# Twenty-five matmuls of zeros at nine places of TensorE's order, in a cross-attention and expert kernel

## Chip, cores and metric

The kernel runs on all eight cores of one Trainium2 chip. Each core takes eight of the 64 sequences and computes them alone; nothing passes between the cores. The metric is the device time in microseconds of the slowest core. Of TensorE's clock the profile gives the share that the throttle granted: 1.00 is 2.4 GHz, 0.50 is 1.2 GHz.

## What is computed

The reference, cut to what matters (64 sequences of 64 rows of 128 numbers, 16 heads of 8, 8 experts):

```
x = x + xattn(layernorm(x), ctx)
x = x + ffn(layernorm(x))

def xattn(q, k):                      # mask is all ones
    qh, kh, vh = heads(q @ w_q), heads(k @ w_k), heads(k @ w_v)
    ph = heads(positions @ w_p)
    ac = (qh + b_u) . kh              # content scores
    bd = left_shift((qh + b_v) . ph)  # position scores, each row moved by its index
    attn = softmax(where(mask, (ac + bd) / sqrt(8), -inf))
    return (attn @ vh) @ w_o

def ffn(x):                           # the expert with the largest gate
    e = argmax(softmax(x @ Wg + bg))
    return gelu(x @ W1[e] + b1[e]) @ W2[e] + b2[e]
```

All inputs and outputs are float32.

## The kernel before, in words

A core's 512 rows are four tiles of 128 rows (two sequences each). A tile's attention is done in two units of eight heads, so there are eight units, 0 to 7. The order of work on each engine is written out by hand: PE_ORDER (line 39) for TensorE, DVE_ORDER for VectorE, ACT_ORDER for ScalarE, POOL_ORDER for GpSimd and SP_ORDER for the queue that stores and loads. Each engine walks through its list in that order, and semaphores hold an item back until its inputs are there. An item of TensorE that waits holds all that follow it.

What the items around the change do:

- `warm` (line 458): fourteen bf16 matmuls of 128x512 from a tile of zeros, as the first work of TensorE.
- `G n` (line 496): position scores of tile n, four products into two PSUM banks. VectorE copies them out with a mask (`gm`, line 376), SyncE stores each unit to DRAM (line 218) and reads it back with each row moved by its index (line 226). That gives the tile `bd` of the unit.
- `S n` (lines 500 to 520): content scores of tile n, units 2n and 2n+1. Two mask products (line 510) come first, one into each of two PSUM banks; the first waits until VectorE has read the bank of unit 2n-2, the second until it has read that of unit 2n-1 (both through `top_s`, line 506). Then four products of queries and keys (line 517).
- `add u` (line 393, VectorE): adds `bd` of unit u to the scores and takes the row maxima, eight pieces a unit. It waits for the transfer that brings `bd`. GpSimd then takes the maxima off (`sub`, line 286) and ScalarE does the exponential (`exp`, line 328).
- `T u` (line 529): four transposes of the exponentials of unit u, into bank 2 or 3; ScalarE copies them out (`pT`, line 331).
- `PV n` (lines 543 and 549): row sums and weighted values of tile n, which need both copies of the tile. VectorE inverts the sums and scales (`rden`, `att`), and `proj n` (line 555) applies the output weights.
- After `S 3` come the gates, expert matrices (`U`, line 583; `Y`, line 603) and the bias rows (`pick`, line 591) of the four tiles, mixed with what is left of attention.

Bank 7 of PSUM holds the key product early on (line 478). ScalarE reads it in eight copies (`kblk`, line 314), and the first `U` writes it again much later.

Of the kernel before, what the change touches and what calls it, by code (L numbers as in the profile page):

```python
# [13 lines left out]
B, T, D = 64, 64, 128  # L14
# [5 lines left out]
HU = H // 2  # L20
# [17 lines left out]
UNITS = [(0, 1), (1, 2), (2, 3), (3, 4), (4, 5), (5, 6), (6, 7), (7, 8)]  # L38
PE_ORDER = [
# [5 lines left out]
    ("pick", 3), ("gate", 2), ("U", 4), ("Y", 2), ("ohT", 2), ("U", 5), ("x2T", 3), ("pick", 4), ("pick", 5),  # L45
# [39 lines left out]
def xattn_moe_kernel(nc, x, front, posn, kin, late, mask, b12_in, w1_in, w2_in, out):  # L85
# [6 lines left out]
    with ctx:  # L92
        def sb(name, shape, dt=F32):
            return ctx.enter_context(nc.sbuf_tensor(name, shape, dt))
# [48 lines left out]
        kblk = sb("kblk", [128, NB, HU, T])  # L143
# [17 lines left out]
        x2T = sb("x2T", [128, NT, 128])  # L161
# [7 lines left out]
        warm = sb("warm", [128, 128], BF16)  # L169
        warm_act = sb("warm_act", [128, 1])  # L170

        ps = ctx.enter_context(nc.psum_tensor("ps", [128, 8, 512], F32))
# [24 lines left out]
        S = {n: ctx.enter_context(nc.semaphore("s_" + n)) for n in names}  # L197
# [245 lines left out]
        def _(pe):  # L443
# [3 lines left out]
            for what, n in PE_ORDER:  # L447
# [8 lines left out]
                if what == "warm":  # L456
                    for _ in range(n):
                        pe.matmul(warm_ps, warm[:], warm[:].unsqueeze(1).broadcast_to([128, 4, 128]), start=True, stop=True)  # L458
                elif what == "xT":
                    pe.wait_ge(S["xn"], 2 * (n + 1))  # L460
                    pe.wait_ge(S["front"], 16)
# [17 lines left out]
                elif what == "v":  # L479
# [3 lines left out]
                    for b in range(NB):  # L483
                        for h2 in range(2):
                            last = pe.matmul(val_ps[64 * h2:64 * h2 + 64, b, :, :], ctxT[:, b * T:(b + 1) * T],
                                             wv.rearrange("k (pr h2 d) -> k pr h2 d", h2=2, d=DK)[:, :, h2, :],
                                             start=True, stop=True)
# [43 lines left out]
                elif what == "PV":  # L531
# [9 lines left out]
                    for hh in range(2):  # L541
                        for q in range(PAIRS):
                            pe.matmul(den_ps[rows[q], :], ones[:, hh, :], probT[:, 2 * n + hh, q, :],  # L543
                                      start=(hh == 0), stop=(hh == 1))
                    for bp in range(2):
                        for hh in range(2):
                            for q in range(PAIRS):
# [3 lines left out]
                                                 start=(hh == 0), stop=(hh == 1))  # L551
# [17 lines left out]
                elif what == "U":  # L569
# [11 lines left out]
                    for e in range(4):  # L581
                        at = (4 * half + e) * D
                        pe.matmul(hid_ps[u][:, 128 * e:128 * e + 128], w1[:, at:at + D], x2T[:, t, :],  # L583
                                  start=(e == 0), stop=False, skip_group_check=True)
                elif what == "pick":
# [4 lines left out]
                    for e in range(4):  # L590
                        last = pe.matmul(hid_ps[u][:, 128 * e:128 * e + 128], pick[:, 4 * half + e, :], ohT[:, t, :],  # L591
                                         start=False, stop=True, skip_group_check=True)
# [80 lines left out]
```

## Time and profile before

| What | Value |
|---|---|
| Time, median of 3 runs | 68.4 us (67.79 to 68.92) |
| Time of the profiled execution | 66.67 us |
| Span of its slowest core (core 3) | 64.9 us |
| Spans of all eight cores | 62.1 to 64.9 us |
| Mean granted TensorE clock of the cores | 0.945 to 1.000 |
| TensorE matmuls busy, core 3 | 53.5 us, 534 instructions |
| VectorE / ScalarE / GpSimd busy, core 3 | 32.9 / 26.4 / 23.5 us |

The span goes from the first to the last instruction of one core. The profiled execution took 1.8 us more than the span of its slowest core, and 1.7 us less than the median of the runs. A TensorE product of float32 operands shows as two instructions. TensorE's busy time counts modelled ends of pipelined matmuls, so starts of successive instructions say more than durations.

### The profile page before, as it was taken

The page shows a single profiled execution, that of the slowest core. Times are in us where ns is not written, and L with a number is a line of the kernel's source. Part 1 is how long each engine was busy: PE and PEld are TensorE (multiplying, and loading weights), DVE is VectorE, ACT ScalarE, POOL GpSimd, SP SyncE. Part 2 cuts the span into 40 slices and gives each one's busy share as a digit, 9 for nine tenths or more (in the row PEclk, how much of TensorE's full clock was granted, in tenths as well). Part 3 has the DMA queues.
Part 4 walks back from the last instruction along what each step waited for, and adds up shares of the span by engine and source line. Part 5 has one row for each costly group of instructions (what it writes and reads, how often), then busy time and mean ns, then how long its engine had stood idle before and what let it go on. Part 6 is the DMA issues. An engine that isn't in the chain of part 4 may idle for free.

```text
span 64.9 us, 1541 instructions; the slowest of 8 cores (62.1 to 64.9 us)
## 1 busy us (share of the span) xinstructions
PE 53.5 (83%) x534; PEld 37.0 (57%) x534; DVE 32.9 (51%) x204; ACT 26.4 (41%) x49; POOL 23.5 (36%) x37
## 2 busy tenths in 40 slices
PE   3999699835982099599859779999999999999950
PEld 1333543611210019371625569989999999999940
DVE  0053655972680867716896988448365440410110
ACT  0900259699202133730463396049441615204300
POOL 6933498889606061650096614301200200000000
PEclk9999999999999975556999999999999999999999
DMA  0598995745978887784600000000000001010011
GB/s 0 148 231 241 262 328 208 276 187 177 178 190 241 307 173 228 190 298 128 165 0 0 10 10 0 0 0 10 0 0 0 0 18 32 0 40 0 11 29 40
DMA packets 4951, 7.07 MB, mean 109 GB/s; under 512 B 752, under 2 KB 2512, under 8 KB 4944
## 3 DMA queue, kind: packets, MB, share of 16 engines
q1 hardware_dynamic: 4656, 6.71, 36.5%
q10 hardware_dynamic: 288, 0.27, 1.4%
q8 instruction: 4, 0.07, 0.4%
q14 instruction: 3, 0.02, 0.1%
HBM read 4.55 MB, written 2.42 MB: 108 GB/s over the span
## 4 chain that ended last, share of the span: by engine, by line
PE 66%; DMA 12%; DVE 9%; ACT 3%; SPq 3%; issue 2%; POOL 2%; DVEq 0%; POOLq 0%
PE ps L583 12%; PE ps L603 12%; PE ps L458 9%; DMA bd<-shifted_rows 7%; DVE sc L393 7%; PE ps L517 6%; DMA shifted_rows<-g_sb 5%; PE ps L529 5%; PE ps L543 3%; PE ps L591 3%; PE ps L549 3%; SPq L226 3%; PE ps L510 2%; PE ps L563 2%; PE ps L496 2%
## 5 line engine op out<-in xcount | busy, mean ns | idle before, releaser
L286 POOL TENSOR_TENSOR sc<-sc,top_s 128x512 f32<-128x512 f32 x8 | 8.3, 1042 | 13.4 <-DVE top_s L393 13.3
L393 DVE CUSTOM_DVE_ANT_0 sc<-ps,bd 128x64 f32<-128x64 f32 x64 | 9.9, 219 | 4.3 <-PE ps L517 2.1
L583 PE MATMUL ps<-x2T,w 128*128 128x128 f32 x64 | 8.8, 283 | 0.0
L328 ACT ACTIVATE sc<-sc 128x512 f32<-128x512 f32 x8 | 5.0, 630 | 9.2 <-POOL sc L286 9.2
L603 PE MATMUL ps<-w,hm 128*128 128x128 f32 x64 | 8.6, 280 | 0.0
L603 PEld LDWEIGHTS ps<-w,hm 128*128 128x128 f32 x64 | 7.8, 192 | 0.0
L583 PEld LDWEIGHTS ps<-x2T,w 128*128 128x128 f32 x64 | 7.7, 191 | 0.2
L331 ACT ACTIVATE probT<-ps 128x512 f32<-128x512 f32 x8 | 4.8, 596 | 5.3 <-PE ps L529 5.1
L458 PE MATMUL ps<-warm 128*128 128x512 bf16 x14 | 5.9, 615 | 1.0 <-POOL warm L234 1.0
L291 POOL TENSOR_TENSOR rstd<-vare,mhalf 128x1 f32<-128x1 f32 x4 | 2.2, 550 | 10.7 <-DVE vare L415 10.7
L376 DVE TENSOR_TENSOR g_sb<-ps,po 128x512 f32<-128x512 f32 x8 | 5.1, 685 | 1.5 <-PE ps L496 1.5
L510 PE MATMUL ps<-mask_neg,query_of 64*128 64x512 bf16 x8 | 2.5, 436 | 4.0 <-DVE top_s L393 3.9
L529 PEld LDWEIGHTS ps<-fr,sc 128*128 128x128 f32 x32 | 4.2, 161 | 2.8 <-issue 2.3
L529 PE MATMUL ps<-fr,sc 128*128 128x128 f32 x32 | 5.6, 317 | 0.2 <-ACT sc L328 0.2
L397 DVE RECIPROCAL rden<-ps 128x128 f32<-128x128 f32 x4 | 3.8, 956 | 3.7 <-PE ps L549 3.7
L341 ACT ACTIVATE hm<-ps 128x512 f32<-128x512 f32 x8 | 4.6, 596 | 2.4 <-PE ps L591 2.4
L440 DVE TENSOR_TENSOR y<-ps,x 128x128 f32<-128x128 f32 x4 | 1.2, 290 | 8.3 <-PE ps L605 8.3
L393 DVE DVE_READ_ACCUMULATOR2_ANT top_s<- 128x1 f32 x64 | 5.2, 82 | 0.0
L517 PE MATMUL ps<-kblk,qu 64*64 64x512 f32 x32 | 5.2, 722 | 0.0
L314 ACT ACTIVATE kblk<-ps,fr 128x512 f32<-128x512 f32 x8 | 5.0, 694 | 0.4 <-PE ps L478 0.4
L496 PE MATMUL ps<-pblk,qv 64*128 64x512 f32 x16 | 4.2, 628 | 0.8 <-ACT qv L310 0.8
L458 PEld LDWEIGHTS ps<-warm 128*128 128x128 bf16 x14 | 1.9, 145 | 4.3 <-issue 3.3
(82 smaller groups left out, 74.8 us busy)
## 6 DMA issues: line engine op xcount, KB each, us to landing
shifted_rows<-g_sb SPq DMA_DIRECT2D x8, 264.0 KB, 3.7
bd<-shifted_rows SPq DMA_DIRECT2D x16, 128.0 KB, 3.5
w<-in_w SPq DMA_DIRECT2D x2, 512.0 KB, 8.9
k_in<-in_kin SPq DMA_DIRECT2D x1, 320.0 KB, 5.4
x_ln<-in_x SPq DMA_DIRECT2D x2, 128.0 KB, 3.5
x_in<-in_x SPq DMA_DIRECT2D x1, 256.0 KB, 7.8
out<-y SPq DMA_DIRECT2D x4, 64.0 KB, 1.6
lt<-in_late SPq DMA_DIRECT2D x1, 176.0 KB, 5.3
```

The source lines that it names most:

```text
L286: pool.tensor_tensor(sc[:, u, :, :], sc[:, u, :, :], top_s[:, u, :].unsqueeze(2).broadcast_to([128, HU, T]), ALU.subtract)\
L314: act.activation(kblk[:, :, n, :], k_ps.rearrange("p (b j) -> p b j", b=NB), ACT.Copy, scale=head_of[:, n:n + 1]).then_inc(S["kblk"], 1)
L328: act.activation(sc[:, u, :, :], sc[:, u, :, :], ACT.Exp, scale=SCALE).then_inc(S["prob"], 1)
L331: act.activation(probT[:, u, :, :], turn_ps[u % 2].rearrange("p (q t) -> p q t", q=4), ACT.Copy)\
L376: dve.tensor_tensor(g_sb[:, u, 0:W].rearrange("p (h c) -> p h c", h=HU), g_ps[u].rearrange("p (h c) -> p h c", h=HU), reach.unsqueeze(1).b ...
L393: dve.tensor_tensor_reduce(sc[:, u, h, :], score_ps[u % 2][:, at], bd[:, u, at], 1.0, -3.0e38, ALU.add, ALU.max, top_s[:, u, h:h + 1]).the ...
L458: pe.matmul(warm_ps, warm[:], warm[:].unsqueeze(1).broadcast_to([128, 4, 128]), start=True, stop=True)
L496: pe.matmul(g_ps[2 * n + hh], qv[rows, 128 * n:128 * n + 128], pblk[rows, :, :].rearrange("p h c -> p (h c)"), start=True, stop=True)\
L517: last = pe.matmul(score_ps[hh][64 * bp:64 * bp + 64, :], qu[rows, T * b:T * b + T], kblk[rows, b, :, :].rearrange("p h j -> p (h j)"), st ...
L529: last = pe.transpose(turn_ps[u % 2][:, 128 * q:128 * q + 128], flat[:, 128 * q:128 * q + 128], ident)
L583: pe.matmul(hid_ps[u][:, 128 * e:128 * e + 128], w1[:, at:at + D], x2T[:, t, :], start=(e == 0), stop=False, skip_group_check=True)
L603: last = pe.matmul(y_ps[t], hm[:, t, e, :], w2[:, e * D:(e + 1) * D], start=(e == 0), stop=False)
```

## The change

In PE_ORDER nine items named `fill` are put in, from the place behind `S 0` to the place ahead of `S 3`. A `fill n` runs n bf16 matmuls of 128x512 from the tile of zeros that `warm` uses, into PSUM bank 7, behind a wait for all eight `kblk` copies. The counts are 3, 2, 4, 4, 2, 2, 3, 3 and 2, together 25. Nothing else differs: no other item moves against another on any engine.

```diff
--- before.py
+++ after.py
@@ -38,8 +38,9 @@
 UNITS = [(0, 1), (1, 2), (2, 3), (3, 4), (4, 5), (5, 6), (6, 7), (7, 8)]
 PE_ORDER = [
     ("warm", 14), ("pos", 0), ("xT", 0), ("q", 0), ("k", 0), ("G", 0), ("G", 1), ("v", 0), ("xT", 1), ("q", 1),
-    ("G", 2), ("S", 0), ("G", 3), ("S", 1), ("T", 0), ("T", 1), ("PV", 0), ("S", 2), ("T", 2), ("proj", 0),
-    ("T", 3), ("S", 3), ("PV", 1), ("T", 4), ("T", 5), ("x2T", 0), ("T", 6), ("gate", 0), ("proj", 1), ("U", 0),
+    ("G", 2), ("S", 0), ("fill", 3), ("G", 3), ("fill", 2), ("S", 1), ("fill", 4), ("T", 0), ("fill", 4), ("T", 1),
+    ("fill", 2), ("PV", 0), ("fill", 2), ("S", 2), ("fill", 3), ("T", 2), ("proj", 0), ("fill", 3), ("T", 3),
+    ("fill", 2), ("S", 3), ("PV", 1), ("T", 4), ("T", 5), ("x2T", 0), ("T", 6), ("gate", 0), ("proj", 1), ("U", 0),
     ("PV", 2), ("U", 1), ("ohT", 0), ("T", 7), ("x2T", 1), ("pick", 0), ("proj", 2), ("gate", 1), ("U", 2),
     ("PV", 3), ("pick", 1), ("U", 3), ("ohT", 1), ("Y", 0), ("proj", 3), ("Y", 1), ("x2T", 2), ("pick", 2),
     ("pick", 3), ("gate", 2), ("U", 4), ("Y", 2), ("ohT", 2), ("U", 5), ("x2T", 3), ("pick", 4), ("pick", 5),
@@ -456,6 +457,10 @@
                 if what == "warm":
                     for _ in range(n):
                         pe.matmul(warm_ps, warm[:], warm[:].unsqueeze(1).broadcast_to([128, 4, 128]), start=True, stop=True)
+                elif what == "fill":
+                    pe.wait_ge(S["kblk"], HU)
+                    for _ in range(n):
+                        pe.matmul(ps[:, 7, :], warm[:], warm[:].unsqueeze(1).broadcast_to([128, 4, 128]), start=True, stop=True)
                 elif what == "xT":
                     pe.wait_ge(S["xn"], 2 * (n + 1))
                     pe.wait_ge(S["front"], 16)
```

## Rows read from the trace of the kernel before

**Rows 1.** Cores view: span and mean granted TensorE clock of three cores.

```profile
core 2: 63.9 us, clock 0.946
core 3: 64.9 us, clock 0.945
core 4: 62.9 us, clock 0.973
```

**Rows 2.** Page, part 2 (core 3): busy tenths of TensorE and its granted clock, 40 slices.

```profile
PE   3999699835982099599859779999999999999950
...
PEclk9999999999999975556999999999999999999999
```

**Rows 3.** Chain that ended last, core 3, by time: start us, us, what.

```profile
16.35 4.53 DMA bd<-shifted_rows
```

**Rows 4.** Timeline of TensorE, core 3, 19 to 34 us: start us, us, instructions, idle before.

```profile
19.66 0.37 PE L510 MATMUL ps<-mask_neg,query_of 64*128 64x512 bf16 x1 [0.40 <-DVE top_s L393]
22.68 0.39 PE L510 MATMUL ps<-mask_neg,query_of 64*128 64x512 bf16 x1 [2.65 <-DVE top_s L393]
...
24.36 1.97 PE L529 MATMUL ps<-fr,sc 128*128 128x128 f32 x8
27.02 1.08 PE L543 MATMUL ps<-probT,lt 128*32 128x128 f32 x16 [0.69 <-ACT probT L331]
...
29.42 1.57 PE L517 MATMUL ps<-kblk,qu 64*64 64x512 f32 x8
...
32.42 0.37 PE L510 MATMUL ps<-mask_neg,query_of 64*128 64x512 bf16 x1 [0.19 <-DVE top_s L393]
33.49 0.39 PE L510 MATMUL ps<-mask_neg,query_of 64*128 64x512 bf16 x1 [0.70 <-DVE top_s L393]
```

**Rows 5.** Windows of core 3: us, busy time by engine, granted clock (PEclk), DMA.

```profile
23.60:30.40 6.80, 6.11 (x74) 3.60 (x66) 3.96 (x35) 2.98 (x5) 2.23 (x3) 0.50 0.77 219
```

**Rows 6.** Windows of core 2, the same columns.

```profile
22.80:26.10 3.30, 3.19 (x13) 1.15 (x14) 1.89 (x13) 0.63 (x1) 1.04 (x1) 0.50 0.80 219
```

**Rows 7.** Timeline of TensorE, core 2, 22 to 29 us.

```profile
22.91 0.60 PE L510 MATMUL ps<-mask_neg,query_of 64*128 64x512 bf16 x1 [1.95 <-DVE top_s L393]
...
27.59 0.64 PE L543 MATMUL ps<-probT,lt 128*32 128x128 f32 x16 [0.74 <-ACT probT L331]
...
28.61 0.39 PE L510 MATMUL ps<-mask_neg,query_of 64*128 64x512 bf16 x2
28.93 1.09 PE L517 MATMUL ps<-kblk,qu 64*64 64x512 f32 x8
```

**Rows 8.** Timeline of TensorE, core 4, 20 to 29 us.

```profile
22.62 0.39 PE L510 MATMUL ps<-mask_neg,query_of 64*128 64x512 bf16 x1 [2.20 <-DVE top_s L393]
...
23.96 1.10 PE L529 MATMUL ps<-fr,sc 128*128 128x128 f32 x8
25.79 0.65 PE L543 MATMUL ps<-probT,lt 128*32 128x128 f32 x16 [0.73 <-ACT probT L331]
...
26.82 0.39 PE L510 MATMUL ps<-mask_neg,query_of 64*128 64x512 bf16 x1
27.66 0.39 PE L510 MATMUL ps<-mask_neg,query_of 64*128 64x512 bf16 x1 [0.46 <-DVE top_s L393]
27.97 1.09 PE L517 MATMUL ps<-kblk,qu 64*64 64x512 f32 x8
```

**Rows 9.** Timeline of TensorE, core 4: pairs of opening matmuls of zeros, four narrow stretches.

```profile
3.52 1.00 PE L458 MATMUL ps<-warm 128*128 128x512 bf16 x2
...
3.94 0.79 PE L458 MATMUL ps<-warm 128*128 128x512 bf16 x2
...
4.35 0.60 PE L458 MATMUL ps<-warm 128*128 128x512 bf16 x2
...
5.21 0.59 PE L458 MATMUL ps<-warm 128*128 128x512 bf16 x2
```

**Rows 10.** Line 458 on core 4, 4.4 to 6 us: duration min/median/max ns, starts.

```profile
L458 PEld LDWEIGHTS ps<-warm x5: 98/98/98, 4.4 to 5.2; 128*128 128x128 bf16 x5
```

## Prediction, made before the changed kernel was run

> **What bounds the kernel now.** I read the cores first, because the metric is the slowest one: core 3 ends last at 64.9 us, core 2 at 63.9, core 4 at 62.9 [rows 1]. Then the page's slices: TensorE is full from about 39 us to the end, and its granted clock is down in the 15th to 19th slice, 22.7 to 30.8 us [rows 2]. So the tail is TensorE's own work at 2.4 GHz, and whatever moves `S 3` moves the end by as much. The question is what sets the start of `S 3`. On core 3 the chain of waits shows it: the transfer of the shifted rows takes 4.53 us up to 20.88 [rows 3], `add 1` can only then run, and the second mask product of `S 1` starts at 22.68 after TensorE stood 2.65 us [rows 4]. From there to `S 2` TensorE itself is the chain. `T 0` and `T 1` follow `S 1` at 24.36 without a pause, `PV 0` follows at 27.02 after 0.69 us for ScalarE's copy, and the products of `S 2` start at 29.42. Between `S 2` and `S 3` there are two pauses, 0.19 and 0.70 us, for VectorE's `add 4` and `add 5` [rows 4].
>
> The windows give the exact stretch of the low clock: 0.50 from 23.6 to 30.4 on core 3 [rows 5], 0.50 from 22.8 to 26.1 on core 2 [rows 6]. Both begin behind the pause inside `S 1`, which was 2.65 and 1.95 us [rows 4, 7]. Core 4 paused 2.20 us there and kept 2.4 GHz: its eight transposes took 1.10 us against 1.97 on core 3 [rows 4, 8]. So a pause there makes the fall possible, not certain. The price of the fall is seen by comparing core 3 with core 4. From the second mask of `S 1` to the products of `S 2` it took 29.42 - 22.68 = 6.74 us on core 3. On core 4 it is 27.97 - 22.62 = 5.35, with 0.46 of waiting in it.
>
> **The change part by part.** It removes nothing. It adds 25 matmuls with a weight load each, to the one engine that is the chain.
>
> *One zero.* The opening zeros of core 4 are the same instruction. They start at 3.52 and 3.94, so 0.42 us apart, and later at 4.35 and 5.21 with four steps between them, so 0.215 apart [rows 9]. That is the same work at 1.2 and at 2.4 GHz, and zeros alone brought the clock up. I take 0.215 us, or 0.42 where the clock is low. The nine waits for `kblk` were met long before; an `S` has the same wait already, so nothing is added (below 0.05 us each, by the gaps between any two items that follow without a pause). Bank 7 is free from the `kblk` copies to the first `U`.
>
> *Weight loads.* Each zero brings a load of 98 ns [rows 10], and the starts 0.215 us apart leave it beside the matmul before. The Trainium skill, "TensorE: Matmul & The Clock Gate", section "The mechanism" (Part 3), says that a weight load overlaps a running matmul only where the row groups differ; here they do not, and by that rule a zero would cost 0.313 us, an estimate that adds 1.8 us to the end through the 18 zeros counted below. The same page, section "Back-to-back issue gap", gives about 131 ns a matmul in a sustained stream of 512 columns, by which the same 18 would cost 1.5 us less. The rows fit neither, and I stay with 0.215.
>
> *The first two places* (3 behind `S 0`, 2 ahead of `S 1`): 5 x 0.215 = 1.08 us later at the first mask of `S 1`. On core 3 that goes from 19.66, less the 0.40 waited there, to 20.34. The second mask is released at 22.68 as before, by the transfer. `G 3` is 0.65 later, but VectorE reads it only behind `add 1`. Cost 0; the cover is the pause of 2.65 (2.20, 1.95). On a core where that pause were under 0.7 us some of the 1.08 would show.
>
> *4 ahead of `T 0`, 4 ahead of `T 1`, 2 ahead of `PV 0`.* No row shows a pause ahead of `T 0` or `T 1`, so 8 x 0.215 = 1.72 us are on the path. The two ahead of `PV 0` (0.43) lie in the 0.69 to 0.74 us that TensorE waits for ScalarE's copy of `T 1`. Behind the delayed `T 1` stand that copy, `exp 2` and `exp 3` on ScalarE, none of them last.
>
> *2 ahead of `S 2`*: 0.43 on the path. From the start of `PV 0` to the products of `S 2` it is then 1.03 (26.82 - 25.79) + 0.43 + 0.32 for two masks side by side (28.93 - 28.61) = 1.78 us [rows 7, 8].
>
> *3 ahead of `T 2`, 3 ahead of `T 3`, 2 ahead of `S 3`*: 1.72 us. TensorE had waits of 0.19 and 0.70 there, and the two masks, which ran one behind the other, now run side by side and give back 0.37. That leaves 1.72 - 0.19 - 0.70 - 0.37 = +0.46.
>
> So 18 zeros are on the path or eat its pauses. Now three replays, at 2.4 GHz if nothing else is said:
>
> - *Core 4 (no low stretch to win back).* `PV 0` goes from 25.79 to 27.51, `S 2` to 27.51 + 1.78 = 29.29 against 27.97, +1.32. Its second mask was released at 27.66, so that is no longer late. With +0.46: **+1.8**, end 64.7.
> - *Core 2 (one low stretch).* `T 0` comes 1.34 behind the second mask (23.96 - 22.62 on core 4), at 24.25. `PV 0` comes 1.83 (25.79 - 23.96) + 1.72 behind that, at 27.80 against 27.59. `S 2` is at 29.58 against 28.93. +0.65 + 0.46 = **+1.1**, end 65.0.
> - *Core 3 (low throughout).* The same at full clock: `T 0` 24.02, `PV 0` 27.57, `S 2` 29.35 against 29.42; its products take 1.09 for 1.57, -0.48; with +0.46 this is **-0.1**, end 64.8. With the clock still down up to `T 0`: four zeros at 0.42 from 24.36 to 26.04, half of the 1.97 of transposes to 27.03, then 0.86 + 0.55 + 0.73 to `PV 0` at 29.17 and `S 2` at 30.95. That is +1.53 - 0.48 + 0.46 = **+1.5**, end 66.4.
>
> In this execution the slowest core thus ends between 65.0 and 66.4, +0.1 to +1.5. In others, another type of core ends last. I take core 2's +1.1, the middle of the three types. Against the profiled execution's 66.67 us (span 64.9 and 1.8 around it) this is 67.8; the runs' median is 1.7 above that execution, so I set it on 68.4: **69.5 us**, 1.6% more.
>
> **The rivals.**
>
> *A. The clock still falls behind the transfer's pause, and zeros run at 0.42.* The zeros ahead of `S 1` shorten the pause only from its front: on core 3 it is still 22.68 - 20.71 = 2.0 us, and core 2 fell after 1.95. For: nothing is put between the two masks, where the pause lies. Against: core 4 paused 2.20 and did not fall. Price on core 3: +1.5 with the low stretch up to `T 0`. If it lasts through `S 2` as it did before, ten zeros cost 0.205 more each and the low clock gives nothing back: 10 x 0.42 + 0.46 = +4.7. Nearest to what is seen is the first, since dense work follows; I take +1.5 to +3, so 69.9 to 71.4. It decides where `T 0` starts at the low clock on the core that ends last.
>
> *B. Faster: timed runs lose more to the clock than the profiled one.* They are 1.7 us longer. If cores like core 3 end last in most of them, with a second mask as late and a low stretch that reaches into `PV 1`, zeros that prevent it give back more than they cost. Full clock gave back 1.6 of core 3's 6.8 us (+1.5 against -0.1); a stretch half as long again gives some 0.8 more: -0.1 - 0.8 = -0.9, and -2 where two such add up. 66.4 to 67.5. Against: no core of the profiled execution shows it.
>
> *C. The transfers set `S 3`.* Where `add 5` waits for its rows so long that the second pause ahead of `S 3` is 2.0 us instead of 0.70, of core 4's +1.8 there remain 1.8 - 1.3 = +0.5, 68.9.
>
> *D. The zeros' weight loads are not hidden.* Where a load of 98 ns starts only when the matmul before it is through, 18 of them add 1.8 to the forecast: 71.3. The starts in rows 9 speak against it.
>
> **How the numbers follow.** Forecast 0.48 (its own range 68.3 to 70.2), A 0.28, B 0.12, C 0.09, D 0.03. A measurement here can tell about 2%, 1.4 us, from no change. The forecast's shifts go to +1.8, so of its 0.48 I put 0.11 above; of A and D 0.28; of B, 0.07 below. Slower 0.39, faster 0.07, same 0.54. Range: 68.0, which leaves out B, to 71.0, which leaves out the far part of A and D.
>
> **What would show it.** Right: in the profile after, zeros 0.215 us apart; the start of `T 0` to `PV 0` 3.5 us instead of 1.83 on a core at full clock; 0.9 us of zeros each ahead of `T 0` and `T 1` with no pause; no pause over 0.3 us ahead of `S 3`; fewer cores with a low stretch from 22 to 31 us, the earlier ones at 15 to 19 unchanged. Wrong: zeros that start more than 0.25 us apart at full clock, a pause left ahead of `T 0` or `T 1` (then the path has slack that I did not see), a low stretch across the zeros themselves (A), or a slowest core whose second mask of `S 1` moved.

## The result

| | Before | Changed |
|---|---|---|
| Median of 20 runs | 67.94 us (66.61 to 69.30) | 68.69 us (67.65 to 70.54) |
| Ratio, 95% interval | | 1.0162 (1.0103 to 1.0221) |
| Spans of the cores, profiled execution | 62.1 to 64.9 us | 63.2 to 66.5 us |

The ratio is taken over the runs without a disturbed, slower state, the medians over all of them. By the ratio the change is 1.6% slower, about 1.1 us; the medians are 0.75 us (1.1%) apart. The forecast was 1.6% and +1.1 us, as 69.5 us on the median of 68.4 that stood there then; the measured 68.69 lies 0.8 us below it, as the median of before fell to 67.94 over 20 runs.

### The profile after

The cores view of the changed kernel, four of eight cores:

```profile
core 1: 65.3 us, clock 0.948
core 2: 66.5 us, clock 0.974
core 3: 64.8 us, clock 0.974
...
core 6: 63.2 us, clock 1.000
```

Against [rows 1] the order has changed. Core 2 ends last, and core 6, with its clock up throughout, ends at 63.2. The page's slices of core 2 (TensorE's busy tenths, then its granted clock):

```profile
PE   4999799646995299989999959999999999999960
...
PEclk9999999999999965899999999999999999999999
```

The clock is down in three slices, where core 3 in [rows 2] had five. Over the cores, low stretches that begin between 22 and 28 us were on four of eight before (cores 0 and 2 from 22.4 and 22.8, core 3 from 23.6, core 7 from 27.4 us) and are on one now (core 2). All nine groups together thus hold the clock up: over its 20 executions the mean clock of the cores is 0.978, against 0.950 to 0.958 for before in the experiments below. What they cost is read on core 3, whose clock stayed up from 18.4 us on. TensorE's timeline, start and length in us:

```profile
22.83 0.39 PE L515 MATMUL ps<-mask_neg,query_of 64*128 64x512 bf16 x1 [1.35 <-DVE top_s L394]
...
24.17 1.04 PE L463 MATMUL ps<-warm 128*128 128x512 bf16 x4
25.04 0.60 PE L534 MATMUL ps<-fr,sc 128*128 128x128 f32 x4
25.48 1.03 PE L463 MATMUL ps<-warm 128*128 128x512 bf16 x4
26.34 0.60 PE L534 MATMUL ps<-fr,sc 128*128 128x128 f32 x4
26.78 0.59 PE L463 MATMUL ps<-warm 128*128 128x512 bf16 x2
27.62 0.64 PE L548 MATMUL ps<-probT,lt 128*32 128x128 f32 x16 [0.25 <-ACT probT L332]
...
28.65 0.60 PE L463 MATMUL ps<-warm 128*128 128x512 bf16 x2
29.19 0.39 PE L515 MATMUL ps<-mask_neg,query_of 64*128 64x512 bf16 x2
29.50 1.09 PE L522 MATMUL ps<-kblk,qu 64*64 64x512 f32 x8
...
33.78 1.09 PE L522 MATMUL ps<-kblk,qu 64*64 64x512 f32 x8
```

Four zeros run from 24.17 to 25.04, so 0.87 us, as in [rows 9]. No pause stands ahead of `T 0` or `T 1`; only ScalarE's copy is still waited for, 0.25 us instead of 0.69 to 0.74 [rows 4, 7, 8], because two zeros now lie in that wait. From the end of `S 1`'s products (24.17) to `PV 0` (27.62) it is 3.45 us, 1.62 more than on core 4 before (1.83). The products of `S 2` follow 1.88 us after `PV 0` starts, and those of `S 3` come 4.28 us after those of `S 2`, with no pause ahead of them. On core 4 before, the products of `S 3` were at

```profile
31.87 1.09 PE L517 MATMUL ps<-kblk,qu 64*64 64x512 f32 x8
```

so 3.90 us behind those of `S 2` [rows 8].

Core 2 shows the other case, the clock falling behind the pause:

```profile
22.87 0.39 PE L515 MATMUL ps<-mask_neg,query_of 64*128 64x512 bf16 x1 [1.95 <-DVE top_s L394]
...
24.63 1.89 PE L463 MATMUL ps<-warm 128*128 128x512 bf16 x4
26.32 1.00 PE L534 MATMUL ps<-fr,sc 128*128 128x128 f32 x4
...
29.30 0.64 PE L548 MATMUL ps<-probT,lt 128*32 128x128 f32 x16 [0.26 <-ACT probT L332]
```

The pause inside `S 1` is 1.95 us, although five zeros ran ahead of it. The window shows the granted clock behind it (us, busy times of TensorE, weight loads, VectorE, ScalarE and GpSimd, clock, share of the DMA engines, GB/s):

```profile
23.70:26.80 3.10, 3.10 (x15) 1.15 (x8) 1.56 (x17) 0.63 (x1) 0.99 (x2) 0.50 0.74 185
```

Here four zeros take 24.63 to 26.32 = 1.69 us, so 0.42 each beside a granted clock of 0.50. The opening zeros of [rows 9], which are also 0.42 apart, stand where the profile's clock column reads 1.00 (core 4, 3.5 to 4.3 us); the level that goes with 0.42 is shown by this window and not by that row. `T 0` starts 3.45 us behind the second mask instead of 2.21 on core 3 (25.04 - 22.83), and core 2 ends 1.7 us behind core 3.

On cores 1 and 5 the early low stretch lasted from 15 to 22 us, and it took the first two places with it. Core 1:

```profile
19.93 1.46 PE L463 MATMUL ps<-warm 128*128 128x512 bf16 x3
21.33 1.45 PE L501 MATMUL ps<-pblk,qv 64*128 64x512 f32 x4
...
23.24 0.39 PE L515 MATMUL ps<-mask_neg,query_of 64*128 64x512 bf16 x2
```

Three zeros take 1.40 us there, and the two masks of `S 1` start together at 23.24 without a wait. VectorE had read the bank of the second one by 22.9 us, so on this core the delay costs some 0.3 us. On core 5 it costs nothing that can be seen: VectorE is done with that bank at 23.1 us, and the second mask follows at 23.18.

### The profile page after: what moved, and what is told of

Read it like the earlier page. It is cut to its first block, busy times and chain, and to the rows that moved or that the text cites. A ratio compares the mean times of both kernels' runs of the same rounds, so it can differ in the third digit from the quotient of the medians.

```text
span 66.5 us, 1591 instructions; the slowest of 8 cores (63.2 to 66.5 us)
## 1 busy us (share of the span) xinstructions
PE 57.6 (87%) x559; PEld 38.2 (57%) x559; DVE 33.4 (50%) x204; ACT 26.1 (39%) x49; POOL 23.5 (35%) x37
## 4 chain that ended last, share of the span: by engine, by line
PE 70%; DMA 12%; DVE 5%; SPq 3%; ACT 2%; issue 2%; POOL 2%; DVEq 0%; POOLq 0%
PE ps L588 12%; PE ps L608 11%; PE ps L459 9%; PE ps L463 8%; DMA bd<-shifted_rows 7%; DMA shifted_rows<-g_sb 5%; PE ps L522 5%; PE ps L534 5%; DVE sc L394 3%; PE ps L596 3%; PE ps L548 3%; SPq L227 3%; PE ps L554 2%; PE ps L568 2%; PE ps L560 2%
## 5 line engine op out<-in xcount | busy, mean ns | idle before, releaser
L463 PE MATMUL ps<-warm 128*128 128x512 bf16 x25 | 7.8, 420 | 0.0
L459 PE MATMUL ps<-warm 128*128 128x512 bf16 x14 | 6.0, 620 | 1.0 <-POOL warm L235 1.0
```

The costliest lines, as they stand in the source:

```text
L463: pe.matmul(ps[:, 7, :], warm[:], warm[:].unsqueeze(1).broadcast_to([128, 4, 128]), start=True, stop=True)
```

## The experiments

All kernels start from the changed one. The theory: a zero costs its stream, 0.215 us, wherever TensorE would not have waited, and nothing inside a wait; what it gives is a clock that does not fall. Runs of one block share their runs of before. "Core" is the mean span of the eight cores, as the median over all executions; it moves less from run to run than the slowest core. "Clock" is the mean granted clock of the cores. A low stretch is one with the clock at 0.50.

| Run | Median us (before) | Ratio, 95% interval | Core us (before) | Clock (before) |
|---|---|---|---|---|
| e1, first two places only | 66.41 (66.95) | none came out | 63.27 (63.39) | 0.967 (0.958) |
| e2, ahead of T 0 and T 1 only | 67.29 (66.95) | 1.0143 (1.0086 to 1.0200) | 63.69 (63.39) | 0.964 (0.958) |
| e3, last three places only | 67.37 (66.95) | 1.0123 (0.9990 to 1.0256) | 63.53 (63.39) | 0.962 (0.958) |
| e4, all counts doubled | 71.61 (66.95) | 1.0761 (1.0661 to 1.0862) | 68.26 (63.39) | 0.987 (0.958) |
| e5, inside the pause of S 1 | 65.66 (67.00) | 0.9838 (0.9777 to 0.9898) | 62.98 (63.55) | 0.981 (0.955) |
| e6, 17 zeros, all in pauses | 65.60 (67.00) | 0.9782 (0.9704 to 0.9861) | 62.76 (63.55) | 0.979 (0.955) |
| e7, zeros of 128 columns | 66.40 (67.00) | 0.9908 (0.9583 to 1.0233) | 63.44 (63.55) | 0.968 (0.955) |
| e8, the change again | 68.12 (67.00) | none came out | 64.21 (63.55) | 0.981 (0.955) |
| e9, early pauses too | 66.52 (67.81) | 0.9760 (0.9676 to 0.9844) | 63.58 (64.34) | 0.996 (0.950) |
| e10, and S 2's masks | 66.92 (67.81) | 0.9743 (0.9646 to 0.9840) | 63.81 (64.34) | 0.997 (0.950) |
| e11, S 1's pause alone | 66.30 (67.81) | 0.9761 (0.9677 to 0.9846) | 63.45 (64.34) | 0.978 (0.950) |
| e12, e6 again | 66.72 (67.81) | 0.9688 (0.9603 to 0.9773) | 63.44 (64.34) | 0.985 (0.950) |

Only e4 and e12 differ from before by more than 2% over their whole intervals.

### Which places cost: e1, e2, e3

```diff
-("fill", 3) ("fill", 2) ("fill", 4) ("fill", 4) ("fill", 2) ("fill", 2) ("fill", 3) ("fill", 3) ("fill", 2)
+("fill", 3) ("fill", 2)                                      e1
+                        ("fill", 4) ("fill", 4)              e2
+                         ("fill", 3) ("fill", 3) ("fill", 2) e3
```

> Only the zeros of the first two places are left (3 behind S 0, 2 ahead of S 1). Theory (a zero costs 0.215 us where TensorE would not wait, and nothing inside a pause): ratio to before 1.000 (0.992 to 1.005), the second mask of S 1 still waits on VectorE on most cores. Rival 1 (25 zeros cost 1.1 us wherever they stand, 0.044 each): 1.003, not to be told apart by time. Rival 2 (the zeros' gain in clock is large and is what the other places spend): 0.985 or less, and fewer cores with a low stretch from 22 to 31 us.

> Only the zeros ahead of T 0 and T 1 are left (4 and 4). Theory: PV 0 is 1.72 us later, S 2 then runs its masks side by side and no longer waits, which takes back 0.8 on a core at full clock: +0.9 us there, more on a core whose S 2 did not wait; ratio 1.013 (1.006 to 1.021). Start of T 0 minus the end of the S 1 products: 0.87 us of zeros, with no pause. Rival 1: 8 x 0.044 = 0.35 us, 1.005. Rival 2: below 1.005.

> Only the zeros between S 2 and S 3 are left (3, 3, 2). Theory: 1.72 us of zeros, of which the two pauses (0.19 and 0.70) and the masks side by side (0.37) take 1.26: +0.46 us, ratio 1.007 (1.000 to 1.013), and no pause ahead of S 3. Rival 1: 0.35 us, 1.005, with the pauses still there.

e1 has no interval; its median lies 0.5 us below before and its mean core 0.1 below. That fits zeros that cost nothing there, and it does not prove a gain. It speaks against the first two places as the carriers of the loss. Rival 2's sign did not come: in e1's profiled execution five of eight cores have a low stretch that begins from 22 us on, four of eight before. The five zeros ahead of the pause do not keep the clock up by themselves.

e2 is 1.4% slower by its ratio, as the theory gave (1.013), and rival 1 (1.005) lies below that interval. The medians are only 1.005 apart, though, so by time alone the case against rival 1 is not strong. e3 fits both (1.007 and 1.005), and its interval holds 1. The traces say more than the times. On core 4 of e2, with the clock up throughout, the second mask of `S 1` and the products of `S 2` start at

```profile
21.78 0.39 PE L515 MATMUL ps<-mask_neg,query_of 64*128 64x512 bf16 x1 [1.61 <-DVE top_s L394]
...
27.92 1.09 PE L522 MATMUL ps<-kblk,qu 64*64 64x512 f32 x8
```

so 6.14 us apart. That is 0.79 more than the 5.35 of core 4 before, whose waits are short, where the theory gave 0.9. On core 5 of e3, with the clock up from 19.4 us on, the products of `S 2` and of `S 3` start at

```profile
27.63 1.09 PE L522 MATMUL ps<-kblk,qu 64*64 64x512 f32 x8
...
31.90 1.09 PE L522 MATMUL ps<-kblk,qu 64*64 64x512 f32 x8
```

so 4.27 us apart, 0.37 more than the 3.90 of core 4 before, where the theory gave 0.46; no pause is left ahead of `S 3`. With the 0.54 us that the two zeros ahead of `S 2` take on core 3 of the change (28.65 to 29.19), the parts add up to 0.79 + 0.37 + 0.54 = 1.70 us. Rival 1's even share of 0.35 us for eight zeros fits e3's trace and not e2's.

None of the three groups alone holds the clock as the nine do together: 0.962 to 0.967 in e1 to e3, 0.981 in e8. What the combination adds was not isolated.

### The price of one zero: e4 and e7

```diff
-("fill", 3) ("fill", 2) ("fill", 4) ("fill", 4) ("fill", 2) ("fill", 2) ("fill", 3) ("fill", 3) ("fill", 2)
+("fill", 6) ("fill", 4) ("fill", 8) ("fill", 8) ("fill", 4) ("fill", 4) ("fill", 6) ("fill", 6) ("fill", 4)  # e4
-pe.matmul(ps[:, 7, :], warm[:], warm[:].unsqueeze(1).broadcast_to([128, 4, 128]), ...)
+pe.matmul(ps[:, 7, 0:128], warm[:], warm[:], ...)  # e7
```

> All nine counts doubled, 50 zeros. Theory: the pauses are used up by the first 25, so the second 25 cost 0.215 each but for those inside the pause of S 1: 1.72 ahead of T 0 and T 1, 0.2 ahead of PV 0, 0.43 ahead of S 2, 1.72 up to S 3, 0 to 0.6 at S 1. That is 4.1 to 4.7 us over the change, 5.2 to 5.8 over before: ratio 1.076 to 1.086. Rival 1: twice 1.1 us, 1.032.

> The change with every zero 128 columns wide instead of 512, places and counts kept, weight loads the same. Theory: the stream sets the price, so a zero is 0.055 us, and 25 of them cost 0.44 ahead of T 0 and T 1, 0.11 ahead of S 2 and nothing up to S 3 (0.44 in 1.26 of pauses): +0.3 to +0.5 us on a core at full clock, ratio 1.005. Rival 4 (the weight load of 98 ns is not hidden): at least 0.098 a zero, +0.8 to +1 us, 1.014.

e4 is 7.6% slower, at the low end of the theory's 1.076 to 1.086 and far from rival 1's 1.032. TensorE's timeline of core 4 of e4, with its clock up:

```profile
23.30 1.90 PE L463 MATMUL ps<-warm 128*128 128x512 bf16 x8
25.04 0.60 PE L534 MATMUL ps<-fr,sc 128*128 128x128 f32 x4
...
28.60 0.65 PE L548 MATMUL ps<-probT,lt 128*32 128x128 f32 x16
```

Eight zeros take 23.30 to 25.04 = 1.74 us, so 0.217 each. The wait ahead of `PV 0` is gone: from the end of `S 1`'s products to `PV 0` it is 5.30 us, 1.85 more than with the single counts.

e7's time is too uncertain to judge (0.958 to 1.023). Its trace decides the price. TensorE's timeline on core 2 at a stretch with the clock up, and the weight loads of that core's zeros (minimum, median and maximum in ns):

```profile
31.28 0.34 PE L463 MATMUL ps<-warm 128*128 128x128 bf16 x3
31.46 0.61 PE L534 MATMUL ps<-fr,sc 128*128 128x128 f32 x4
```

```profile
L463 PEld LDWEIGHTS ps<-warm x25: 95/98/152, 17.4 to 32.7; 128*128 128x128 bf16 x25
```

Three zeros of 128 columns take 0.18 us (31.28 to 31.46), 0.06 each, although each has a load of 98 ns. So the stream sets the price, and a zero's load costs nothing visible even beside a matmul shorter than itself: rival D of the prediction is out. The small zeros did not hold the clock: low stretches began between 20.8 and 24 us on five of eight cores, and the mean clock is 0.968 against 0.981 for the change in the same block.

### Zeros inside the pause: e5, e6, e11, e12

```diff
 # S n, mask products
                     for hh in range(2):
...
                         pe.matmul(score_ps[hh], query_of[rows, ...], mask_neg[rows, ...], start=True, stop=False, ...)
+                        if hh == 0:
+                            for _ in range({1: 5}.get(n, 0)):      # e5; e6: {1: 5, 3: 3}; e11: {1: 6}
+                                pe.matmul(ps[:, 7, :], warm[:], ...)
```

In e5 the first two places stay and the other seven are empty. e6 has besides 2 zeros ahead of `PV 0`, 3 between the masks of `S 3` and 2 ahead of the first `x2T`. e11 has no other zeros. e12 is e6.

> The zeros of the first two places stay (3 and 2), and 5 zeros stand between the two mask products of S 1, where TensorE waits for the transfer; none elsewhere. Theory: 1.08 us inside a pause of 1.2 to 2 us on the cores whose rows come late costs nothing there, and the clock does not fall behind the pause: cores with a low stretch from 22 to 31 us become rare; ratio 0.985 to 1.000. Cores with a short pause lose up to 0.9 us, but they do not end last. Rival 3 (the fall behind the pause does not come from the idle engine, so zeros do not prevent it): clock as before, ratio 0.998 to 1.010.

> As the one before, with 2 more ahead of PV 0 (pause 0.73), 3 between the masks of S 3 (0.70) and 2 ahead of the first x2T (0.58): 17 zeros, all in places where TensorE waited. Theory: ratio 0.985 to 1.000, within 0.003 of the one before. Rival 1 (0.044 us a zero wherever it stands): +0.7 us, 1.011.

> Six zeros between the two masks of S 1 and none elsewhere. Theory: the pause is what lets the clock fall, so 1.3 us of work inside it is enough: ratio 0.980 to 1.000, low stretches that begin between 22 and 24 us on at most 1 core in 8. Rival 6 (the zeros behind S 0 and ahead of S 1 are needed as well): as many low stretches there as before, ratio 0.995 to 1.010.

> The 17 zeros in pauses once more, beside the three other runs on one chip. Theory: ratio 0.970 to 0.988, mean clock of the cores 0.975 or more against 0.955 to 0.960 of before; if the first run was luck: 0.990 to 1.005.

All four are faster than before by 1.6 to 3.1%, and none of the four intervals holds 1. All four gained more than expected: e5, e6, e11 and e12 lie below the lower ends of their ranges (0.985, 0.985, 0.980 and 0.970). Why the gain is larger was not isolated. e6 is 0.006 below e5, not within 0.003, with intervals that overlap.

The mean clock goes from 0.950 to 0.955 up to 0.978 to 0.985. In the profiled executions, low stretches that begin from 22 us on are on one core in eight in e5, none in e6 and e11, one in e12. Behind the pause of `S 1` itself, between 22 and 24 us, one begins on 15 of 32 cores where that pause holds no zeros (3 before, 2 in e1, 6 in e2, 4 in e3) and on none of the 32 cores of e5, e6, e11 and e12. That answers rival 3: the fall comes from the idle engine. Rival 6 falls with e11, where no low stretch begins behind the pause and the ratio is 0.976. Two of its cores fell ahead of it all the same, at 21.1 and 21.2 us, behind waits of 1.86 and 2.25 us ahead of the first mask, where that kernel has no zeros; there the six zeros ran at the low clock and took 2.5 and 2.7 us. The slowest core of e5 (core 5) shows a pause with zeros and one without:

```profile
20.25 1.25 PE L520 MATMUL ps<-warm 128*128 128x512 bf16 x5
21.43 0.39 PE L515 MATMUL ps<-mask_neg,query_of 64*128 64x512 bf16 x1
...
25.62 0.39 PE L515 MATMUL ps<-mask_neg,query_of 64*128 64x512 bf16 x1
27.92 0.58 PE L515 MATMUL ps<-mask_neg,query_of 64*128 64x512 bf16 x1 [1.91 <-DVE top_s L394]
28.42 1.98 PE L525 MATMUL ps<-kblk,qu 64*64 64x512 f32 x8
```

In `S 1` five zeros fill the time between the masks and the second follows at once. Inside `S 2`, where there are none, TensorE stood 1.91 us, and behind that pause the products take 1.98 us for 1.09: a low stretch begins there, as it did on core 7 before at 27.4 us.

### Does every low stretch cost? e9 and e10

```diff
-    ("xT", 1), ("q", 1), ("G", 2),
+    ("xT", 1), ("early", 5), ("q", 1), ("idle", 3), ("G", 2),   # e9, e10: zeros into banks 4 and 6
-                            for _ in range({1: 5, 3: 3}.get(n, 0)):
+                            for _ in range({1: 5, 2: 3, 3: 3}.get(n, 0)):   # e10 only
```

> The 17 zeros in pauses, and 8 more in the two pauses ahead of q 1 (5) and of G 2 (3), where the low stretches between 14 and 22 us begin. Theory (the clock only pays where TensorE's own work sets the next start, and work up to the second mask of S 1 is covered by the transfer): low stretches between 14 and 22 us become rare, the time stays within 0.005 of the run with 17 zeros, ratio 0.973 to 0.985. Rival 5 (every low stretch that goes is worth 0.5 to 1 us of the end): 0.960 to 0.970.

> As the one before, with 3 zeros also between the two masks of S 2. Theory: on cores where VectorE's rows for S 2 come late the pause there (up to 1.9 us) is filled and no low stretch begins at 27 to 29 us; on cores where S 2 does not wait 0.65 us are lost, of which the waits behind S 2 give nothing back. Ratio within 0.006 of the one before, either way; by the slowest core alone it may go to 0.970.

In the profiled execution of e9 no core falls at all. The cores view, by die:

```profile
die 0 (median of its cores): 63.8 us, clock 1.000
die 1 (median of its cores): 63.6 us, clock 1.000
```

The mean clock over all runs is 0.996, against 0.985 in e12. Yet the time is no better: 0.976 against e12's 0.969, 0.007 apart instead of within 0.005, with intervals that overlap, and the mean core is 63.58 against 63.44. The two profiled executions show how. The first masks of `S 1` start 0.48 us earlier in e9 than in e12 (20.42 and 20.90 us, mean of the cores), but the second ones do not (22.57 and 22.51): on five cores of e9 the second mask waits 0.3 to 1.5 us for VectorE, which waits for the transfer, on one core of e12. So in these executions what the early low stretches cost is covered by the transfer, as expected. Rival 5 (0.960 to 0.970) fits badly; e9's interval begins at 0.968 and does not quite exclude it. e10 is within 0.002 of e9: zeros between the masks of `S 2` give and take nothing that can be measured.

### The change among its variants: e8

> The change itself, unedited, on the same chip as its variants. Theory: cores without a low stretch end 1.8 us later than such cores of before, cores with low stretches 1 to 1.5 later; ratio 1.010 to 1.022. If the parts add up: the first two places 0, T 0.9, S 2 0.4, the last three 0.46.

The medians, 68.12 against 67.00, are 1.017 apart; no interval came out. The mean core is 0.66 us later and the slowest 1.1. In the same block, 17 zeros in pauses hold the clock as well (0.979 against 0.981) and the mean core ends 1.45 us earlier (62.76 against 64.21). That difference is the price of the places, and of eight zeros more, with the clock the same. The split by cores did not come out as expected. Cores with the clock up throughout end at 63.67 us (mean of 16), 1.2 later than the 62.44 of such cores of before (mean of 8) instead of 1.8; cores with a mean clock near 0.973, which is one low stretch, end at 64.59 (30 cores) against 62.64 (48), 1.95 later instead of 1 to 1.5. The mean clock does not tell where a stretch lay, nor how long a core waited for its rows.

## Why the prediction was right, and where it was not

- **The bound.** Right: TensorE from the second mask of `S 1` to the end. From the products of `S 3` to the end of the span it is 31.0 us on core 4 before (31.87 to 62.9) and on cores 3 and 2 now (33.78 to 64.8, 35.46 to 66.5), so whatever moved `S 3` moved the end.
- **One zero.** Right: 0.215 predicted, 0.87 us for four measured. The rule of the Trainium skill ("TensorE: Matmul & The Clock Gate", section "The mechanism") that would have made it 0.313 does not fit these rows; e7's loads of 98 ns beside zeros 0.06 us apart go against it directly. The 131 ns of the Trainium skill (same page, section "Back-to-back issue gap") do not appear either: zeros at full clock start 0.217 us apart here and in e4.
- **The first two places.** Predicted 0. Right where the clock was up, and e1 agrees. On cores 1 and 5 the early low stretch reached over them, which the prediction did not see: it said that the early stretches would be unchanged. On core 1 the cover was used up and some 0.3 us showed.
- **T 0, T 1 and PV 0.** 1.72 predicted; 1.62 measured. The waits were as said: none ahead of the transposes, and the two zeros ahead of `PV 0` hidden. The sign given to look for was misworded: "the start of `T 0` to `PV 0`" is 2.58 us; the 3.5 us holds from the end of `S 1`'s products (3.45).
- **S 2.** 1.78 us from `PV 0` to the products predicted, 1.88 measured. The 0.10 more stands between zeros and masks: two zeros take 0.54 us up to the mask instead of 0.43. It is as long behind four zeros in e4 (29.62 to 30.59, 0.97 us) and behind two of 128 columns in e7 (29.72 to 29.94, 0.22 us), so it belongs to the change from zeros to masks and not to a zero. Its cause is not shown.
- **Up to S 3.** +0.46 predicted; 4.28 - (31.87 - 27.97) = +0.38 measured against core 4 of before (its `S 3` products at 31.87), pauses gone.
- **The sum.** From the second mask of `S 1` to the products of `S 3`, core 3 now takes 33.78 - 22.83 = 10.95 us, core 4 before took 31.87 - 22.62 = 9.25: +1.70 at full clock, for the +1.8 of the replay. The 10.95 us is the same on cores 0, 4, 6 and 7 now, so there TensorE alone sets it. Before, it was not the same: 9.48 us on core 1, but 10.39 and 10.36 on cores 5 and 6, where TensorE waited longer for VectorE inside `S 2` and `S 3`. Core 6 before:

```profile
22.12 0.39 PE L510 MATMUL ps<-mask_neg,query_of 64*128 64x512 bf16 x1 [1.60 <-DVE top_s L393]
...
32.16 0.39 PE L510 MATMUL ps<-mask_neg,query_of 64*128 64x512 bf16 x1 [1.38 <-DVE top_s L393]
32.48 1.09 PE L517 MATMUL ps<-kblk,qu 64*64 64x512 f32 x8
```

So the change costs such a core 0.6 us. The prediction took core 4's short pauses for those of every core at full clock; its +1.8 is the upper end, and e8's mean of 1.2 lies between.

- **The core that ends last.** Here the path was rival A's and not the forecast's. In the profiled execution the clock of the slowest core fell behind a pause of 1.95 us and stayed low up to `T 0`, across zeros, which the prediction had named as a sign of being wrong. The slowest core of e8's profiled execution is of the same kind (core 0, low from 24.1 to 27.5 us), and in all 20 executions of the change the slowest core had a mean clock of 0.975 or less, so at least one low stretch. The prediction had worked out an end of 66.4 us for that case on core 3, and core 2 ended at 66.5; core 2 itself had ended at 63.9 before, so this agreement is one of the slowest core with the slowest core.
- **The number.** That the ratio met the forecast's 1.6% is in part luck. The +1.1 us was the middle of three types of core, in which the slowest kept its clock up. What was measured is the slowest core with a low stretch across zeros (+1.6 in the profiled executions) against slowest cores of before that had low stretches too.
- **The rivals.** B (faster) did not come about with the zeros at these places, but e5, e6, e11 and e12 show that its mechanism pays where the zeros cost nothing. C, which the prediction priced with a second pause of 2.0 us, is there in part: the pauses of 1.3 and 1.4 us ahead of `S 3` on cores 5 and 6 before took up zeros as it said. Those cores did not end last.

What was only argued: no run has the zeros ahead of `PV 0` and `S 2` alone, so their share stands on the trace. e3's share stands on its trace too, as its interval is too wide. Why the nine groups hold the clock together when no group did alone is open.

## What to carry over

Filler that keeps an engine's clock up belongs inside the wait, behind the instruction that is ready and ahead of the one that is not. Put ahead of work that would have run at once, it costs its full length, and that can be more than the clock gives back. Look at which stretch of low clock lies on the chain at all: here the early ones, covered by a transfer, cost little or nothing, and taking them away gained nothing that could be measured.

## What had not been expected of the hardware

The clock fell behind a pause of 1.95 us on core 2, before and after, and not behind one of 2.20 on core 4 [rows 7, 8], so the length of one pause alone does not decide. With five or six zeros in the middle of that pause the clock fell behind it on none of 32 cores (e5, e6, e11, e12), without them on 15 of 32 (before, e1, e2, e3). A weight load of 98 ns beside zeros that start 0.06 us apart left no gap between them.
